# Casts of later weights and the filling of a DRAM buffer, issued during the FFN and not during attention

### Which function is being tuned?

```python
# layer 0
xn = layernorm(x)
s = attn(xn, Wq, bq, Wk, bk, We, Wr, Wc, bc, Wo, bo)     # q, k normed per head, low-rank scores, output projection
g = silu(ffn(xn, w_gate, w_up, w_down))                  # every operand through a blockwise FP4 quantize + dequantize
x = x + s * g
# layer 1
xn = layernorm(x)
s = hgrn(xn, Wi, Wf, Wg, conv_i, conv_f, g_norm, Wo)     # causal conv, gates, scan over time
g = silu(moe(xn, We, be, Wg, bg))                        # 8 experts, top 2: rows sorted by expert
x = x + s * g
```

### What was edited?

The thirteen fills leave SyncE's loop over the attention tiles and go out in the FFN, one at the first hidden slice of tiles 3 to 15; their source is now the gate weights' buffer and not the query weights'. SyncE's wait for them moves behind the FFN's units. The casts were issued at every second unit from unit 16 on, 26 in the attention stage and 18 in the FFN up to unit 102; now one goes out at every unit from unit 68, the first of the FFN, to unit 111.

```diff
@@ sp_program, loop over attention tiles
-            if 2 <= t < 15:
-                x0 = 3 * (t - 2)
-                e.dma_start(out=xs_d[128 * x0:128 * (x0 + 3), :].rearrange("(b p) d -> p b d", p=128),
-                            in_=wq_sb[:, 0:3 * D].rearrange("p (b d) -> p b d", d=D)).then_inc(sm("xs_fill"), 16)
@@ behind it
         e.wait_ge(sm("s_st"), 16 * NT)
-        e.wait_ge(sm("xs_fill"), 16 * 13)
@@ sp_program, loop over FFN units
             if kind == "H" and b == 0 and a >= 5:
                 zT_store(a - 5)
+            if kind == "H" and b == 0 and 3 <= a < 16:
+                x0 = 3 * (a - 3)
+                e.dma_start(out=xs_d[128 * x0:128 * (x0 + 3), :].rearrange("(b p) d -> p b d", p=128),
+                            in_=wgT[:, 0:3 * D].rearrange("p (b d) -> p b d", d=D)).then_inc(sm("xs_fill"), 16)
@@ behind it
+        e.wait_ge(sm("xs_fill"), 16 * 13)
         group_load(0)
@@ pool_program, loop over all units
             unit_scale(i)
-            if i >= 16 and i % 2 == 0 and done < len(CASTS):
+            if i >= NWA and done < len(CASTS):
                 cast(done)
                 done += 1
```

### What does the profiler show before the change?

One profiled execution on the slowest core, in us unless ns is written; L12 is line 12 of the kernel. 1 busy time (PEld: TensorE's weight loads), 2 busy tenths in 40 slices (PEclk: granted clock), 3 DMA queues, 4 the chain that ended last, 5 costly groups with the idle time before them and its releaser, 6 DMA issues.

```text
span 1836.4 us, 22182 instructions; the slowest of 8 cores (1817.6 to 1836.4 us)
## 1 busy us (share of the span) xinstructions
PE 1214.0 (66%) x5715; PEld 556.1 (30%) x5827; DVE 1334.5 (73%) x1827; ACT 642.4 (35%) x1049; POOL 503.7 (27%) x341
## 2 busy tenths in 40 slices
PE   1046363536643475998998998975568888888166
PEld 0012121212221132443443443432223334333022
DVE  6779888999996396689888898847755465555444
ACT  2122323333332221343343433344434444454342
POOL 3122222222222022234344343353700000000276
PEclk9977676767776688999999999988878899899588
DMA  9756999999997379365754544479974435443898
GB/s 186 170 127 135 226 212 232 225 209 221 219 207 165 98 121 164 73 124 119 168 133 103 130 106 113 102 230 299 320 165 115 113 101 127 118 109 99 273 310 306
DMA packets 341037, 310.83 MB, mean 169 GB/s; under 512 B 270236, under 2 KB 278828, under 8 KB 339572
## 3 DMA queue, kind: packets, MB, share of 16 engines
q1 hardware_dynamic: 314164, 210.82, 47.8%
q0 software_dynamic: 15520, 78.15, 18.9%
q10 hardware_dynamic: 11232, 20.45, 3.4%
HBM read 197.25 MB, written 108.27 MB: 166 GB/s over the span
## 4 chain that ended last, share of the span: by engine, by line
PE 30%; DVE 24%; issue 17%; DMA 13%; SPq 7%; POOL 4%; ACT 2%; DVEq 1%; ACTq 0%; POOLq 0%
PE pp L1559 8%; PE pp L1513 7%; DVE ubuf L912 6%; DVE uam L897 6%; PE pp L1416 5%; PE pp L1418 5%; PE pp L1437 4%; SPq L497 3%; DVE uam L903 3%; DMA gb<-ys_d,idx 2%; POOL xs_d L1282 2%; DVE usc L900 2%; DMA ubuf<-wg_nat 2%; SPq L352 1%; DMA ubuf<-wu_nat 1%
## 5 line engine op out<-in xcount | busy, mean ns | idle before, releaser
L1203 POOL TENSOR_TENSOR ubig<-ubig,usc 128x1024 bf16<-128x1024 bf16 (+1 forms) x136 | 252.9, 1860 | 765.8 <-DVE ubig L915 765.8
L1416 PE MATMUL pp<-wgT,xqT 128*128 128x512 bf16 (+1 forms) x808 | 299.0, 378 | 74.3 <-DVE ubuf L892 46.7
L1418 PE MATMUL pp<-wuT,xqT 128*128 128x512 bf16 (+1 forms) x810 | 298.5, 378 | 0.6 <-issue 0.2
L567 ACT ACTIVATE ubig<-ubuf 128x1024 bf16<-128x1024 f32 (+1 forms) x136 | 138.3, 1017 | 449.4 <-DVE ubuf L905 384.3
L1513 PE MATMUL pp<-xn1T,wim 128*128 128x512 bf16 (+1 forms) x883 | 204.9, 391 | 85.8 <-ACT slg L767 78.9
L1344 PE MATMUL pp<-bias,sel 65*128 65x512 bf16 x102 | 46.7, 458 | 306.5 <-DMA xnT<-xnbf 179.6
L897 DVE TENSOR_REDUCE uam<-ubuf 128x64 f32<-128x1024 f32 (+1 forms) x136 | 158.6, 1166 | 65.0 <-DMA ubuf<-wg_nat 23.1
L1437 PE MATMUL pp<-wdT,hqT 128*128 128x512 bf16 x713 | 174.7, 392 | 26.6 <-DMA wdT<-wdq_d 19.0
L915 DVE SCALAR_TENSOR_TENSOR ubig<-ubig,ubuf 128x1024 bf16<-128x1024 bf16 (+1 forms) x136 | 177.7, 1306 | 14.8 <-DVE ubuf L912 0.9
L905 DVE TENSOR_TENSOR ubuf<-ubuf,uam 128x1024 f32<-128x1024 f32 (+1 forms) x136 | 172.7, 1270 | 15.3 <-DVE uam L903 1.4
L1023 DVE SCALAR_TENSOR_TENSOR ci<-rawi,conv_i_sb,ci 128x512 f32<-128x512 f32 (+1 forms) x120 | 80.5, 671 | 120.7 <-ACT ci L734 112.0
(11 more groups left out here) (199 smaller groups left out, 1864.2 us busy)
## 6 DMA issues: line engine op xcount, KB each, us to landing
ys_d<-ysh ACTq DMA_DIRECT2D x78, 256.0 KB, 2.7
xbuf<-xin SPq DMA_DIRECT2D x34, 512.0 KB, 5.8
weE_d<-WeE POOLq DMA_DIRECT2D x32, 512.0 KB, 7.6
wec<-weE_d POOLq DMA_DIRECT2D x8, 2048.0 KB
ubuf<-wg_nat SPq DMA_DIRECT2D x22, 512.0 KB, 4.0
ubuf<-wu_nat SPq DMA_DIRECT2D x22, 512.0 KB, 5.6
xs_d<-wq_sb SPq DMA_DIRECT2D x13, 768.0 KB, 10.2
s_scr<-s_t SPq DMA_DIRECT2D x17, 512.0 KB, 8.0
```

The lines of the kernel that those rows point to most:

```text
L567: e.activation(out=ubig[i % R][:, 0:width(i)], in_=ubuf[i % R][:, 0:width(i)], func=AF.Abs, scale=BIGK).then_inc(sm("u_big"), 1)
L1203: e.tensor_tensor(out=out, in0=out, in1=each16(usc[r], nb), op=ALU.mult).then_inc(sm("u_full"), 1)
L1416: e.matmul(pp[2 * (s % 3)][:, 0:n], lhs, wgT[:, IFF * k + o:IFF * k + o + n], start=(k == 0), stop=(k == KC - 1))
L1418: ins = e.matmul(pp[2 * (s % 3) + 1][:, 0:n], lhs, wuT[:, IFF * k + o:IFF * k + o + n], start=(k == 0), stop=(k == KC - 1))
```

### What were the times without the change?

| what | before |
|---|---|
| time, median of 3 runs | 1856.12 us (1849.13 to 1938.37) |
| the profiled execution's own time | 1838.16 us |
| its span, slowest core | 1836.4 us |
| VectorE busy | 1334.5 us, 73% |
| TensorE matmul busy | 1214.0 us, 66% |
| GpSimd busy | 503.7 us, 27% |
| hardware queue q1, share of 16 engines | 47.8% |
| software queue q0 (GpSimd: casts, gathers), share of 16 engines | 18.9% |

### What was expected?

VectorE was taken to pace the attention stage, TensorE and VectorE, both near 90% busy, the FFN. The sum 1856 - 15 + 8 + 3 = 1852 us was taken as 1849 for a shorter SyncE queue, 8 times in 10 between 1818 and 1882.

### Did it help?

Slower: a run takes 4.8% more time than it did.

The kernel became slower: 1.048 times the kernel before, 95% interval 1.034 to 1.062. The median was 1946.17 us (1925.79 to 1989.05); the profiled execution took 1925.79 us, with a span of 1923.9 us. Some executions had one die at a lower clock, which widens these medians; the ratios here leave them out.

A forecast was written before the change was run, and what follows sets the result against it.

The forecast's parts named there:

- the gain: Attention stage: most DMA work relieved was hidden behind VectorE; two thirds of 22 us above steady idle return, about 15 us.
- The 21 us of idle time from 500 to 600 us: Late attention stage: VectorE's idle time, read as unnamed waits for full DMA engines, against 8 us in a steady stretch.
- 3 us credited to a shorter SyncE queue: Attention stage: part of the fills leaves SyncE's in-order queue, so 1849 us was taken in place of 1852.
- the start of the FFN: Down-projection, already waiting 19 us for weights: five more casts, 18 us of DMA time, around their transposes; 8 us charged.
- the steady FFN: Later FFN tiles: DMA share rises from 0.60 to a bearable 0.92; transposes a little slower, 3 us charged.
- The way to the other side: FFN: TensorE's transposes queue behind casts and fills, 3 us in 17 tiles, plus 18 at start: 1910 us; slower by over 2%: 0.12.

### Why was the prediction wrong?

The prediction gave 1849 us, between 1818 and 1882; the kernel took 1946.17 us, 1.048 times the time before.

- **The main cause.** The casts go out at one per unit of FFN work where it was one per two, and that holds up SyncE's in-order queue of transposes, stores and reloads. With this alone, the fills left in place, the kernel took 1.045 times the time before; with the fills alone moved, 0.998. At one per two units, with fills and most casts in the FFN, it took 1.011. All casts at one per unit in the attention stage took 1.035, with the FFN's first input 88 us late. So the cost is the casts' pace far more than their place.

- **Right in the main: the gain.** The forecast was that 15 us come back in the attention stage, most of the DMA work there being hidden. The first FFN input came 11 us sooner, and 12 with the casts alone moved. It came in the first part of the stage: from 200 to 300 us VectorE went from 82.7 to 92.7 us busy. The 21 us of idle time from 500 to 600 us, which the forecast also put down to full DMA engines, stayed (78.9 us busy before, 75.2 after, at a DMA share of 0.79 and then 0.53). Of the 3 us credited to a shorter SyncE queue, the fills alone won 2.6 there, and nothing of that was left at the end.

- **Mis-sized: the start of the FFN.** The forecast charged 8 us for casts among the transposes of the down weights; from the first to the fifth tile input it took 51 us more (160.8 against 109.5). The charge was taken from DMA time, five more casts of 3.7 us. What was lost is SyncE's time: its transposes stand in one queue in order, and while one takes long to issue, those of the hidden slices and of the next inputs stand behind. Some 34 of the 51 us lie between the second and the third input. There the first three transposes of the down weights took 8 to 10 us to issue before and 27 to 55 after, on the eight cores. With the casts held back for ten units the stretch from the first to the fifth input took 102.9 us; with casts at one per two units it took 124.0, and the three transposes 9 to 11.

- **Failed: the steady FFN.** The forecast added up the DMA share, 0.60 plus 0.22 plus 0.10, and called 0.92 bearable since the attention stage bore more; it charged 3 us. From the sixth to the thirteenth input each tile took 40.5 us and not 33.8, 47 us in all. The sum itself was off: the 0.22 is six more casts in 100 us, as if the window of 0.60 held casts at the old pace, but it held three, so that nine more are due, 0.33, and the sum is 1.03. That 0.94 was measured there, near the 0.92, is luck, since the tiles had slowed down. Yet the right sum would not have given the cost either. The share is the wrong measure here, as it tells nothing of how long one transfer takes to issue and to land, and who waits for it. The FFN has a loop per tile through SyncE and GpSimd: a store that must land, the reload of its buffer that must land, GpSimd's product, the next unit, its transpose, the next store. One turn without waits for VectorE took about 22 us before, an estimate from landings of 5.6 and 4.0 us, 8.5 us of GpSimd and 4 us of SyncE's issues. With the casts alone moved, on core 5, the store landed after 8.5 us and the reload after 8.7, and from 923.74 to 963.06 us SyncE's four issues in the loop took 12.3 us, one of them 8.03; that turn took 39.3 us, past the tile's 34. In the chain of waits from 920 to 1080 us SyncE's issues of unit transposes are the largest part, 28.9%, ahead of either landing. With the same casts and the reload replaced by a copy that nobody waits for, so that the kernel computes with old contents of the buffer, the tiles took 33.2 us at a DMA share of 1.03, and the ratio fell from 1.045 to 1.021, while the start of the FFN kept its loss (170 us).

- **The way to the other side.** It was named as transposes queueing behind casts and fills, 3 us a tile, at 1910 us; the direction held. But it blamed the transposes for TensorE in the steady tiles too, and there transposes that landed after 8 and 11 us cost nothing once the reload was out of the loop. It also let fills count like casts; alone they cost nothing (0.998), and with the casts the ratio was 1.048 where the casts by themselves had 1.045, well within the intervals.

- **Open.** Why a cast holds back SyncE's issues so much, at the start of the FFN above all, was not tried apart. The rows bear on it. From 605 to 810 us of the kernel with the casts alone moved, core 5 (packets, MB, share of 16 engines):

```profile
q1 hardware_dynamic: 39355, 13.07, 47.8%
q0 software_dynamic: 624, 10.49, 38.1%
```

Worked out as share x 205 us x 16 / packets, a packet of the casts holds an engine for 2.0 us, and one of SyncE's queue for 0.04 us, both estimates. A transpose of many small packets may thus wait behind a few long ones. The Trainium skill, "DMA: Bandwidth & Descriptors", section "Queues, rings and completion order", states that each DMA engine goes round between its queues packet by packet; the landings of the hidden slices' transposes from 880 to 1080 us, core 5, grown from 3.1 us before to 11.3 with the casts alone moved, agree with that, but no run here changed the size of packets, so it isn't shown.

### What carries over to other kernels?

Before work for the DMA engines is moved or its pace raised, look for loops in the receiving stage that hold a landing: a store, a wait in an in-order queue, a reload of the same buffer, the engine that waits for it. Add up one turn of the loop, the issues of the in-order queue included, and compare it with the tile's time; that slack, and not the busy share, says how much slower the transfers of a turn may get together (here some 11 us of 34). Count also how many of the moved transfers the stretch already holds before theirs are added. Background transfers are to be judged by pace, and a half pace over a longer stretch can be nearly free (1.011 here) where the full pace isn't (1.048). A third buffer, or a store and a reload that don't follow each other at once, should loosen such a loop; neither was tried here.

### What was not expected of the hardware?

At the start of the FFN, from 600 to 700 us of after, the DMA engines were busy at a share of 0.85 while moving 94 GB/s, against 157 GB/s at a share of 0.64 in the attention stage of the same run. SyncE's queue from 645 to 704 us of after, core 5 (start us, us, then the issues merged):

```profile
645.25 40.79 SPq L492 DMA_TRANSPOSE wdT<-wdq_d  x3
686.13 7.66 SPq L352 DMA_TRANSPOSE hqT<-ubig  x1
693.84 4.20 SPq L492 DMA_TRANSPOSE wdT<-wdq_d  x3
```

and the same place before:

```profile
650.68 8.30 SPq L497 DMA_TRANSPOSE wdT<-wdq_d  x3
...
661.66 7.41 SPq L497 DMA_TRANSPOSE wdT<-wdq_d  x3
```

Three transposes kept SyncE 41 us with five casts issued from 636 to 665 us, against 8 us; the next group took 4 us. The issue of a transfer is thus no fixed price. With the casts held back, at one per two units, and at one per unit, the first three took 4.6, 9.5 and 41 us on core 5; that fits a price that grows with what other queues have under way, though how it comes about isn't shown. The Trainium skill, "Perfetto Trace Analysis", section "What "DMA-bound" means", counts an issuing engine's sequencer that is solid with DMA slices as a limit of its own, beside the DMA engines. From 645 to 704 us the queue is hardly ever idle, which agrees; but the DMA engines are at a share of 1.18 there too, moving 108 GB/s, so this stretch doesn't tell the two limits apart.
